# Linear attention stage: retrieval by gated queries summed in PSUM, y joined to the out-projection, mask work on two engines

## The chip, the cores and the metric

The kernel runs on the 8 cores of one Trainium2 chip. Each core takes one of the 8 batch rows (256 tokens of 128 features) through the same program; the cores exchange nothing. The time is the device time of the slowest core in microseconds (us).

Names of engines as the profile has them: PE is TensorE (matmuls; PEld its weight loads, that is the stationary operand), DVE is VectorE, ACT is ScalarE, POOL is GpSimd, SP is SyncE.

## The reference, cut to what matters

The network is a chain of six blocks on x: a feed-forward block (FFN), the linear attention block, the FFN again, a routed block, a latent attention block, and the routed block again. Only the linear attention block is touched. With y the layer norm of x, in one batch row:

```
H, dk, SEG, N = 16, 8, 32, 8                      # heads, head width, segment, segments
q, k, v  = rmsnorm(y) @ Wq.T, ... Wk.T, ... Wv.T
pq, pk   = elu(q) + 1, elu(k) + 1
S_chunk[n]      = sum over the tokens c of segment n of pk[c] (outer) v[c]     # per head 8x8
boundary[n]     = S_chunk[0] + ... + S_chunk[n]
inter[t]        = pq[t] @ (boundary[n(t)] - S_chunk[n(t)])
intra[t]        = sum over c <= t in the segment of (pq[t].pk[c]) v[c]
denom[t]        = pq[t] . (sum of pk up to t) + 1e-6
attn_out        = ((inter + intra) / denom) @ Wo.T
gates[t, 0..8]  = softmax([u[t].mean(y of segment n) if n < n(t), u[t].running mean]) / scaled
h_retrieved[t]  = sum over n of gates[t, n] * (pq[t] @ boundary[n])
block(y)        = gates[t, 8] * (y + attn_out) + h_retrieved
x               = x + block(y)
```

## The kernel before, in words

The program is written by hand in the order in which each engine is to run it, with semaphores between engines; there is no scheduler or planner. `lin_tensor`, `lin_scalar`, `lin_gpsimd` and `lin_vector` are the PE, ACT, POOL and DVE parts of the linear stage. The 256 tokens are two halves h = 0, 1 of 128. Seven boundary states are needed (NST = 7); the first half of the tokens needs three of them (FIRST - 1 = 3). All matmuls of the stage are fp32, and the profile records each as two PE instructions. PSUM has 8 banks of 512 fp32 columns.

The steps that matter, in their order:

- PE turns pq and pk to feature-major in bank 5; ACT copies them to `l_pqT` and `l_pkT` (lines 532 and 533).
- DVE makes four masked copies of the turned queries, `l_pqm` (line 577), so that one 32-row tile of PE can serve four heads; then the gate scores `l_sc` with their negated maximum `l_mx` (lines 580 and 582), the product `l_prod` for the denominator (line 585), and the block-diagonal states `l_state`, 7 x 128 columns (line 587). Meanwhile POOL builds `l_vs` from the values (line 549), and PE sums the segments (line 479). ACT exponentiates the gates (line 536).
- `scores(h)` (line 416) are 8 matmuls on 32x64 tiles of the PE array into banks 2 to 5; DVE multiplies them by a causal mask into `l_a` (line 594, `weigh_pairs`). `pairs(h)` (line 426) are 32 matmuls on 64x32 tiles with `l_a`; `carried(k)` (line 433) adds what comes from earlier segments. Both sum in banks 6 and 7.
- The retrieval: `retrieve` (line 407) multiplies a half's turned queries, as stationary operand, by all states at once (384 columns for h = 0; 512 + 384 for h = 1) into banks 0 and 1. DVE multiplies by the gates per token (line 600, `weigh_states`) and sums over the states: for h = 1 with one reduction (line 618), for h = 0 POOL does it (lines 554 and 555).
- The denominator goes through ACT (Ln, Exp of minus that: lines 540 and 542) and one correction step on DVE (lines 610, 613 and 614).
- The end: DVE multiplies the sums by the reciprocal (line 623, `l_oT`), PE projects (line 510), DVE adds gate x y to the retrieved part (line 626), adds that to x (line 628), and adds gate x projection to x (line 631).
- Behind it PE makes weights for a later stage (`latent_weights_tensor`, line 1251 on), then runs filler matmuls (`keep_warm`, line 289) until the next layer norm's y arrives and is turned (line 304). In the second FFN, PE also runs `latent_bias_tensor` (lines 1259 and 1260), whose first matmul has one column repeated 128 times as its stationary operand.

Of the kernel before, what the change touches and what calls it, by code (L numbers as in the profile page):

```python
# [12 lines left out]
ALU = mybir.AluOpType  # L13
# [136 lines left out]
def build(nc, x_in, w_in, c_in, out):  # L150
    with ExitStack() as ctx:
        def sb(name, shape, dt=F32):
            return ctx.enter_context(nc.sbuf_tensor(name, shape, dt))
# [206 lines left out]
        def mix_weights(act, step):  # L360
# [5 lines left out]
            for n, (name, mu) in enumerate((("wr", "mu_r"), ("wk", "mu_k"))):  # L366
# [23 lines left out]
        LIN_SEMS = ("scaled mean qk vu m g_psum g sc_psum mcur qk_min exp pqk v pT_psum pqT pkT masked zc prod den_psum "  # L390
                                "mx gates gates_done segments states state scores0 scores1 a0 a1 ret_psum weighed "
                                "hret num rec oT out_psum")
# [9 lines left out]
        def retrieved(h):  # L402
            return banks[:, 0:(NST if h else FIRST - 1) * D]

        def retrieve(pe, h, first, last):

            return pe.matmul(retrieved(h)[:, first * D:last * D], l_pqT[:, h * P:(h + 1) * P], l_state[:, first:last, :],
                             start=True, stop=True)

        def lin_tensor(pe, S):  # L410
            def scores(h):
# [79 lines left out]
            pe.wait_ge(*S("state", 1))  # L491
            pe.wait_ge(*S("mx", 1))
            carried(1)
            retrieve(pe, 0, 0, FIRST - 1).then_inc(S["ret_psum"], 1)
            pe.wait_ge(*S("a0", 1))
            scores(1)

            pe.wait_ge(*S("weighed", 1))
            retrieve(pe, 1, 0, PER_BANK)
            retrieve(pe, 1, PER_BANK, NST).then_inc(S["ret_psum"], 1)  # L500
            pairs(0)
            pe.wait_ge(*S("a1", 1))

            carried(2)
            carried(3)
            pairs(1).then_inc(S["num"], 1)
            keep_warm(pe, bank[2], 3)
            pe.wait_ge(*S("oT", 1))
            for h in range(HALVES):
                ins = pe.matmul(bank[0][:, h * P:(h + 1) * P], l_oT[:, h * P:(h + 1) * P], w("l_o"), start=True, stop=True)  # L510
            ins.then_inc(S["out_psum"], 1)

        def lin_scalar(act, step, S):
            norm_scalar(act, S, 2)
# [13 lines left out]
            ins.then_inc(S["v"], 1)  # L528
            act.wait_ge(*S("g_psum", 1))
            act.activation(l_g[:], bank[7][:, 0:NSEG], ACT.Copy, scale=SCALE_L / SEG).then_inc(S["g"], 1)  # L530
            act.wait_ge(*S("pT_psum", 1))
            act.activation(l_pqT[:], bank[5][:, 0:T], ACT.Copy).then_inc(S["pqT"], 1)
            act.activation(l_pkT[:], bank[5][:, T:2 * T], ACT.Copy).then_inc(S["pkT"], 1)
            act.wait_ge(*S("mx", 1))
            for h in range(HALVES):
                ins = act.activation(l_eg[:, h, :], l_sc[:, h, :], ACT.Exp, bias=l_mx[:, h:h + 1], accum_out=l_sum[:, h:h + 1])
            ins.then_inc(S["gates"], 1)

            act.wait_ge(*S("den_psum", 1))
            act.activation(l_ln[:], bank[1][:, 0:T], ACT.Ln, bias=c("eps")).then_inc(S["rec"], 1)  # L540
            act.wait_ge(*S("rec", 1))
            act.activation(l_raw[:], l_ln[:], ACT.Exp, scale=-1.0).then_inc(S["rec"], 1)

        def lin_gpsimd(pool, S):
            step = pool_step
            pool.wait_ge(*S("v", 1))
            for h, n0, n1 in ((0, 0, FIRST), (1, FIRST, NST)):
                n = n1 - n0
                ins = pool.tensor_tensor(l_vs[:, n0:n1, :].rearrange("p n (k v) -> p n k v", v=LK),
                                         values_of(h).unsqueeze(1).to_broadcast([P, n, LH, LK]),  # L550
                                         c("upto")[:, 0:n].unsqueeze(2).unsqueeze(3).to_broadcast([P, n, LH, LK]), ALU.mult)
            ins.then_inc(S["segments"], 1)
            pool.wait_ge(*S("weighed", 1))
            step.then(pool.tensor_tensor(l_part[:], l_ret[:, NST, :], l_ret[:, NST + 1, :], ALU.add))
            pool.tensor_tensor(l_hret[:, 0, :], l_part[:], l_ret[:, NST + 2, :], ALU.add).then_inc(S["hret"], 1)

        def lin_vector(dve, step, S):
            norm_vector(dve, step, S, [(1e-6, 0.0)])
# [14 lines left out]
                dve.wait_ge(*S("exp", h + 1))  # L573
                dve.tensor_tensor(l_pqk[:, h, :], l_e[:, h, :], l_q1[:, h, :], ALU.max).then_inc(S["pqk"], 1)
            dve.wait_ge(*S("pqT", 1))
            for n in range(COPIES):
                dve.tensor_scalar(l_pqm[:, n, :], l_pqT[:], c("strips")[:, n:n + 1], None, ALU.mult).then_inc(S["masked"], 1)

            dve.wait_ge(*S("sc_psum", 1))
# [17 lines left out]
            def weigh_states(h):  # L597
                n, at = (NST, 0) if h else (FIRST - 1, NST)
                dve.wait_ge(*S("ret_psum", h + 1))
                dve.tensor_tensor(l_ret[:, at:at + n, :], retrieved(h).rearrange("p (n d) -> p n d", d=D),  # L600
                                  l_gates[:, h, 0:n].unsqueeze(2).to_broadcast([P, n, D]), ALU.mult).then_inc(S["weighed"], 1)
# [6 lines left out]
            dve.wait_ge(*S("gates_done", 1))  # L608
            dve.wait_ge(*S("rec", 1))
# [12 lines left out]
            num = banks[:, 6 * 512:8 * 512].rearrange("p (k c) -> p k c", k=P // CHUNK)[:, :, 0:P].rearrange("p k (h q) -> p k h q", h=HALVES)  # L622
            dve.tensor_tensor(chunks(l_oT[:]), num, chunks(l_rec[:]), ALU.mult).then_inc(S["oT"], 1)
            dve.wait_ge(*S("hret", 1))
            for h in range(HALVES):
# [3 lines left out]
            dve.wait_ge(*S("out_psum", 1))  # L629
            for h in range(HALVES):  # L630
                ins = dve.scalar_tensor_tensor(x[:, h, :], bank[0][:, h * P:(h + 1) * P], l_gates[:, h, NSEG:NSEG + 1], x[:, h, :],
                                               ALU.mult, ALU.add)
            ins.then_inc(S["x_done"], 1)
            dve.wait_ge(*S("x_done", 1))
# [974 lines left out]
```

## Time and profile before

| | us |
|---|---|
| median of 3 runs (187.15 to 187.17) | 187.16 |
| the profiled execution, device time | 187.1 |
| its span (slowest core, core 6; the cores lie from 184.3 to 185.3) | 185.3 |
| PE busy | 166.8 (90%) |
| DVE busy | 123.4 (67%) |
| ACT busy | 76.6 (41%) |
| POOL busy | 21.0 (11%) |

The times in the profile count from the start of core 6's span. The linear stage lies at about 17.9 to 35.5 us; what the change touches begins at 22.7. The granted TensorE clock is 1.000 on all eight cores, which is the 2.4 GHz level. All eight cores show the stage with the same durations to about 0.02 us, shifted as a whole. A line of the timeline is: start, time, engine, line and operation, out<-in with tile and shape, xcount for merged instructions, and in brackets how long the engine was idle before and what released it.

### The profile page before, as it was taken

The page shows a single profiled execution, that of the slowest core. Times are in us where ns is not written, and L with a number is a line of the kernel's source. Part 1 is how long each engine was busy: PE and PEld are TensorE (multiplying, and loading weights), DVE is VectorE, ACT ScalarE, POOL GpSimd, SP SyncE. Part 2 cuts the span into 40 slices and gives each one's busy share as a digit, 9 for nine tenths or more (in the row PEclk, how much of TensorE's full clock was granted, in tenths as well). Part 3 has the DMA queues.
Part 4 walks back from the last instruction along what each step waited for, and adds up shares of the span by engine and source line. Part 5 has one row for each costly group of instructions (what it writes and reads, how often), then busy time and mean ns, then how long its engine had stood idle before and what let it go on. Part 6 is the DMA issues. An engine that isn't in the chain of part 4 may idle for free.

```text
span 185.3 us, 3973 instructions; the slowest of 8 cores (184.3 to 185.3 us)
## 1 busy us (share of the span) xinstructions
PE 166.8 (90%) x1566; PEld 107.7 (58%) x1566; DVE 123.4 (67%) x447; ACT 76.6 (41%) x202; POOL 21.0 (11%) x56
## 2 busy tenths in 40 slices
PE   0798988999999999988897999989999999988984
PEld 0596735766475646637575355556665755553852
DVE  0428599847889999954644765311898999995361
ACT  2644630154543555404424535471353436342360
POOL 8030302000001020007001000000000102000600
DMA  6997000000000000000000000000000000000000
GB/s 135 258 319 273 6 4 4 0 0 2 4 0 4 2 0 4 0 0 4 0 0 0 4 2 0 4 0 2 0 0 4 5 0 4 0 2 0 4 0 28
DMA packets 1427, 4.97 MB, mean 27 GB/s; under 512 B 128, under 2 KB 896, under 8 KB 1280
## 3 DMA queue, kind: packets, MB, share of 16 engines
q1 hardware_dynamic: 1264, 4.52, 8.2%
q10 hardware_dynamic: 144, 0.20, 0.6%
q8 instruction: 12, 0.20, 0.4%
q14 instruction: 7, 0.06, 0.1%
HBM read 4.59 MB, written 0.13 MB: 25 GB/s over the span
## 4 chain that ended last, share of the span: by engine, by line
PE 45%; DVE 43%; issue 5%; ACT 3%; DMA 2%; POOL 0%; SPq 0%; DVEq 0%; ACTq 0%
DVE r_part L1151 20%; PE bank L289 7%; PE bank L1317 4%; DVE g_mx L1112 4%; PE bank L712 4%; PE bank L1292 3%; PE bank L294 3%; PE bank L1334 2%; DMA c_sb<-c_dram 2%; PE bank L304 2%; DVE g_oT L1119 1%; DVE a_mx L1443 1%; DVE l_a L594 1%; PE bank L886 1%; PE bank L902 1%
## 5 line engine op out<-in xcount | busy, mean ns | idle before, releaser
L1151 DVE SCALAR_TENSOR_TENSOR r_part<-r_e,r_level,c_sb 2x256 f32<-2x256 f32 x94 | 44.4, 472 | 3.0
L289 PE MATMUL bank<-c_sb 128*128 128x256 f32 x104 | 28.7, 409 | 5.3 <-DMA c_sb<-c_dram 4.9
L289 PEld LDWEIGHTS bank<-c_sb 128*128 128x128 f32 x104 | 19.0, 201 | 9.3 <-DMA c_sb<-c_dram 4.9
L294 PE MATMUL bank<-identb 128*128 128x512 bf16 x78 | 22.7, 381 | 1.6 <-DVE r_part L1151 0.3
L1443 DVE TENSOR_REDUCE a_mx<-bank 128x2 f32<-128x512 f32 x16 | 10.3, 686 | 5.9 <-PE bank L1292 5.9
L294 PEld LDWEIGHTS bank<-identb 128*128 128x128 bf16 x78 | 6.6, 98 | 9.9 <-DVE r_part L1151 4.9
L1387 ACT ACTIVATE wide<-bank 128x512 f32<-128x512 f32 x16 | 8.9, 596 | 6.3 <-PE bank L1321 6.3
L281 ACT ACTIVATE rs_l<-mean_var,c_sb 128x2 f32<-128x2 f32 x6 | 1.8, 296 | 20.7 <-DVE mean_var L237 20.7
L1292 PE MATMUL bank<-a_km,l_a 64*128 64x512 f32 x32 | 9.6, 623 | 0.5 <-DVE a_km L1439 0.5
L1317 PE MATMUL bank<-l_a,a_km 64*128 64x256 f32 x64 | 9.5, 389 | 0.5 <-ACT a_mT L1381 0.5
L1087 POOL TENSOR_TENSOR g_mb<-g_mx,c_sb 128x8 bf16<-128x8 f32 x4 | 1.4, 362 | 70.7 <-DVE g_mx L1112 70.7
L984 ACT ACTIVATE g_p<-bank 128x768 f32<-128x768 f32 x8 | 6.5, 811 | 5.0 <-PE bank L745 5.0
L1112 DVE TENSOR_REDUCE g_mx<-bank 128x4 f32<-128x768 f32 x8 | 7.6, 954 | 0.8 <-PE bank L728 0.6
L1317 PEld LDWEIGHTS bank<-l_a,a_km 64*128 64x128 f32 x64 | 5.2, 186 | 4.9 <-ACT a_mT L1381 1.8
L712 PE MATMUL bank<-g_zT,w_sb 128*128 128x256 f32 x32 | 7.4, 386 | 0.4 <-ACT g_zT L1011 0.4
L712 PEld LDWEIGHTS bank<-g_zT,w_sb 128*128 128x128 f32 x32 | 5.9, 190 | 2.2 <-ACT g_zT L1011 1.4
L739 PE MATMUL bank<-g_q,g_k 64*64 64x192 f32 (+1 forms) x128 | 6.9, 309 | 0.0
L1151 DVE DVE_READ_ACCUMULATOR r_part<-r_e,r_level,c_sb 2x1 f32 x94 | 6.7, 71 | 0.0
L752 PE MATMUL bank<-g_p,g_v 128*32 128x192 f32 x128 | 5.9, 326 | 0.0
L234 DVE BATCH_NORM_STATS2 stats<-x 128x6 f32<-128x128 f32 x12 | 2.9, 285 | 4.3 <-DMA c_sb<-c_dram 4.1
L728 PE MATMUL bank<-g_k,g_q 64*64 64x192 f32 (+1 forms) x128 | 5.7, 305 | 0.0
L309 ACT ACTIVATE yT<-bank 128x256 f32<-128x256 f32 x6 | 2.3, 386 | 7.4 <-PE bank L304 7.4
(291 smaller groups left out, 321.6 us busy)
## 6 DMA issues: line engine op xcount, KB each, us to landing
w_sb<-w_dram SPq DMA_DIRECT2D x1, 2374.5 KB, 16.1
c_sb<-c_dram SPq DMA_DIRECT2D x1, 884.0 KB, 8.3
w_sb<-w_dram SPq DMA_DIRECT2D x1, 385.0 KB, 16.6
w_sb<-w_dram SPq DMA_DIRECT2D x1, 384.5 KB, 8.9
w_sb<-w_dram ACTq DMA_DIRECT2D x1, 193.0 KB, 3.3
c_sb<-c_dram SPq DMA_DIRECT2D x1, 129.0 KB, 3.7
x<-x_dram SPq DMA_DIRECT2D x1, 128.0 KB, 3.5
out_dram<-x SPq DMA_DIRECT2D x1, 128.0 KB, 1.8
```

What stands on the lines that cost most here:

```text
L289: pe.matmul(to[:, 0:T], ident, c_sb[:, 0:T], start=True, stop=True)
L294: pe.matmul(to[:, :], identb[:], identb[:].unsqueeze(1).to_broadcast([P, 4, P]), start=True, stop=True)
L712: ins = pe.matmul(to[:, j * T:(j + 1) * T], w_sb[:, at:at + P], g_zT[:], start=True, stop=True)
L739: pe.matmul(bank[first + j][cells, at:at + hi - lo], g_k[rows, pair, wd * WIN:(wd + 1) * WIN], g_q[rows, pair, lo:hi], start=True, stop=Fa ...
L752: ins = pe.matmul(to[u * E_COLS:(u + 1) * E_COLS, h * WIN:h * WIN + KEYS], stationary(h, u), g_p[:, 2 * s + u // 2, u % 2, h * KEYS:(h + 1 ...
L984: act.activation(g_p[:, pair, :, :], two_banks(TURNED_AT[pair])[:, :, 0:SPAN], ACT.Exp).then_inc(S["p"], 1)
L1112: dve.tensor_reduce(g_mx[:, s, :, :, i].rearrange("p h j -> p j h"), two_banks(SCORES_AT[pair])[:, :, 0:SPAN].rearrange("p j (h k) -> p j ...
L1151: ins = dve.scalar_tensor_tensor(r_part[:], r_e[:, 0:T], level, c("share", ROUTES).to_broadcast([ROUTES, T]), ALU.min, ALU.mult, accum_out ...
L1292: pe.matmul(bank[SCORES_IN[i % len(SCORES_IN)]][:, :], a_f[rows_of(g), 0, h * P:(h + 1) * P], a_km[rows_of(g), 2 * r:2 * r + 2, :], start= ...
L1317: pe.matmul(bank[TURNED_IN[n]][:, s * T:(s + 1) * T], a_km[rows_of(g), 2 * r + s, k * P:(k + 1) * P], a_f[rows_of(g), 0, :], start=True, s ...
L1387: act.activation(a_pT[:, i % PROBS, :, :].rearrange("p s t -> p (s t)"), bank[TURNED_IN[i]][:, :], ACT.Exp)\
L1443: dve.tensor_reduce(a_mx[:, r, h, g, :], bank[SCORES_IN[i % len(SCORES_IN)]].rearrange("p (s k) -> p s k", s=2), AX_X, ALU.max, negate=Tru ...
```

## The change

Four edits, all in the linear stage.

1. Retrieval. The gates are applied to the queries instead of the results. PE spreads each gate column over the 128 partitions (a matmul whose stationary operand is one column of `l_gates` repeated 128 times, moving operand the identity), DVE multiplies that by the turned queries into `l_gq` (`weigh_queries`, in place of `weigh_states`), and PE multiplies each of the ten blocks by its state and sums in bank 2 (`retrieve`). The reduction on DVE and the two sums on POOL are gone.
2. y enters bank 3 by two identity matmuls ahead of the out-projection, which is then accumulated there; the gate x y step on DVE is gone, and so are the three fillers that stood there. x takes the retrieved sum directly from PSUM.
3. Two of the four masks are made by ACT instead of DVE.
4. The denominator plus 1e-6 is copied by ACT instead of DVE; its sign is folded into the correction step, which becomes a SCALAR_TENSOR_TENSOR. On DVE the gates are now made ahead of the first `weigh_pairs` instead of behind it.

On PE, from the denominator matmul to the out-projection (`l_pqm` masked queries, `l_pqT` turned queries, `l_a` masked scores, `l_v` values; `c_sb` are constants, here the identity in L431 and L517). Before:

```order
L489 MATMUL bank<-l_prod,c_sb 128x256
L433 MATMUL bank<-l_pqT,l_state 128x64
L407 MATMUL bank<-l_state,l_pqT 128x384
L416 MATMUL bank<-l_pqm,l_pkT 64x256 x8
L407 MATMUL bank<-l_state,l_pqT 128x512
L407 MATMUL bank<-l_state,l_pqT 128x384
L426 MATMUL bank<-l_a,l_v 32x64 x32
L433 MATMUL bank<-l_pqT,l_state 128x64 x2
L426 MATMUL bank<-l_a,l_v 32x64 x32
L289 MATMUL bank<-c_sb 128x256 x3
L510 MATMUL bank<-w_sb,l_oT 128x128 x2
```

The same stretch of PE in the changed kernel:

```order
L497 MATMUL bank<-l_prod,c_sb 128x256
L426 MATMUL bank<-l_pqT,l_state 128x64
L431 MATMUL bank<-c_sb,l_gates 128x128 x3
L409 MATMUL bank<-l_pqm,l_pkT 64x256 x8
L431 MATMUL bank<-c_sb,l_gates 128x128 x7
L419 MATMUL bank<-l_a,l_v 32x64 x32
L426 MATMUL bank<-l_pqT,l_state 128x64 x2
L419 MATMUL bank<-l_a,l_v 32x64 x32
L439 MATMUL bank<-l_state,l_gq 128x128 x3
L517 MATMUL bank<-y,c_sb 128x128 x2
L439 MATMUL bank<-l_state,l_gq 128x128 x7
L521 MATMUL bank<-w_sb,l_oT 128x128 x2
```

The retrieval matmuls (L407) are replaced by as many columns of gate spreading (L431), and where three fillers stood there are twelve matmuls of 128 columns ahead of the projection.

On DVE, from the states to the second `weigh_pairs`, before:

```order
L587 TENSOR_TENSOR l_state<-bank,c_sb 128x896
L594 TENSOR_TENSOR l_a<-bank,c_sb 128x1024
L605 RECIPROCAL l_inv<-l_sum 128x2
L606 TENSOR_TENSOR l_gates<-l_eg,l_inv 128x18
L610 TENSOR_SCALAR l_den<-bank 128x256
L600 TENSOR_TENSOR l_ret<-bank,l_gates 128x384
L613 TENSOR_TENSOR l_fix<-l_den,l_raw 128x256
L614 SCALAR_TENSOR_TENSOR l_rec<-l_fix,l_raw 128x256
L594 TENSOR_TENSOR l_a<-bank,c_sb 128x1024
```

And in the changed kernel:

```order
L600 TENSOR_TENSOR l_state<-bank,c_sb 128x896
L617 RECIPROCAL l_inv<-l_sum 128x2
L618 TENSOR_TENSOR l_gates<-l_eg,l_inv 128x18
L607 TENSOR_TENSOR l_a<-bank,c_sb 128x1024
L613 TENSOR_TENSOR l_gq<-bank,l_pqT 128x384
L624 SCALAR_TENSOR_TENSOR l_fix<-l_den,l_raw 128x256
L625 SCALAR_TENSOR_TENSOR l_rec<-l_fix,l_raw 128x256
L607 TENSOR_TENSOR l_a<-bank,c_sb 128x1024
```

The two small gate instructions (L605, L606) moved ahead of the first `l_a`, and the copy of the denominator (L610) is no longer there.

The diff, cut to its core:

```
@@ shapes and PSUM places @@
-        def retrieve(pe, h, first, last):
-            return pe.matmul(retrieved(h)[:, first * D:last * D], l_pqT[:, h * P:(h + 1) * P], l_state[:, first:last, :], ...)
+        def gated(h):
+            return banks[:, 0:(NST if h else FIRST - 1) * D].rearrange("p (n t) -> p n t", t=P), (slice(0, NST) if h else slice(NST, NST + FIRST - 1))
@@ lin_tensor @@
+            def spread_gates(h):
+                for n in range(NST if h else FIRST - 1):
+                    ins = pe.matmul(gated(h)[0][:, n, :], l_gates[:, h, n:n + 1].to_broadcast([P, P]), ident, start=True, stop=True, ...)
+                ins.then_inc(S["spread_gates"], 1)
+            def retrieve(h):
+                at, states = gated(h)[1].start, NST if h else FIRST - 1
+                pe.wait_ge(*S("weighed", h + 1))
+                for n in range(states):
+                    ins = pe.matmul(bank[2][:, h * P:(h + 1) * P], l_gq[:, at + n, :], l_state[:, n, :], start=h + n == 0, stop=n == states - 1, ...)
+                if h:
+                    ins.then_inc(S["hret"], 1)
...
             carried(1)
-            retrieve(pe, 0, 0, FIRST - 1).then_inc(S["ret_psum"], 1)
+            pe.wait_ge(*S("gates_done", 1))
+            spread_gates(0)
             pe.wait_ge(*S("a0", 1))
             scores(1)
+            pe.wait_ge(*S("den", 1))
             pe.wait_ge(*S("weighed", 1))
-            retrieve(pe, 1, 0, PER_BANK)
-            retrieve(pe, 1, PER_BANK, NST).then_inc(S["ret_psum"], 1)
+            spread_gates(1)
             pairs(0)
...
             pairs(1).then_inc(S["num"], 1)
-            keep_warm(pe, bank[2], 3)
+            retrieve(0)
+            for h in range(HALVES):
+                pe.matmul(bank[3][:, h * P:(h + 1) * P], ident, y[:, h, :], start=h == 0, stop=False, ...)
+            retrieve(1)
             pe.wait_ge(*S("oT", 1))
             for h in range(HALVES):
-                ins = pe.matmul(bank[0][:, h * P:(h + 1) * P], l_oT[:, h * P:(h + 1) * P], w("l_o"), start=True, stop=True)
+                ins = pe.matmul(bank[3][:, h * P:(h + 1) * P], l_oT[:, h * P:(h + 1) * P], w("l_o"), start=False, stop=h == HALVES - 1, ...)
@@ lin_scalar @@
+            act.wait_ge(*S("pqT", 1))
+            for n in (2, 3):
+                act.activation(l_pqm[:, n, :], l_pqT[:], ACT.Copy, scale=c("strips")[:, n:n + 1]).then_inc(S["masked"], 1)
...
             act.activation(l_ln[:], bank[1][:, 0:T], ACT.Ln, bias=c("eps")).then_inc(S["rec"], 1)
+            act.activation(l_den[:], bank[1][:, 0:T], ACT.Identity, bias=c("eps")).then_inc(S["den"], 1)
@@ lin_gpsimd @@
-            pool.wait_ge(*S("weighed", 1))
-            step.then(pool.tensor_tensor(l_part[:], l_ret[:, NST, :], l_ret[:, NST + 1, :], ALU.add))
-            pool.tensor_tensor(l_hret[:, 0, :], l_part[:], l_ret[:, NST + 2, :], ALU.add).then_inc(S["hret"], 1)
@@ lin_vector @@
-            for n in range(COPIES):
+            for n in (0, 1):
                 dve.tensor_scalar(l_pqm[:, n, :], l_pqT[:], c("strips")[:, n:n + 1], None, ALU.mult).then_inc(S["masked"], 1)
...
-            weigh_pairs(0)
             dve.wait_ge(*S("gates", 1))
             (reciprocal and l_gates as before)
-            step.then(dve.tensor_scalar(l_den[:], bank[1][:, 0:T], 1e-6, -1.0, ALU.add, ALU.mult))
-            weigh_states(0)
+            weigh_pairs(0)
+            weigh_queries(0)
+            dve.wait_ge(*S("den", 1))
             dve.wait_ge(*S("rec", 2))
-            step.then(dve.tensor_tensor(l_fix[:], l_den[:], l_raw[:], ALU.mult))
+            step.then(dve.scalar_tensor_tensor(l_fix[:], l_den[:], -1.0, l_raw[:], ALU.mult, ALU.mult))
             step.then(dve.scalar_tensor_tensor(l_rec[:], l_fix[:], 2.0, l_raw[:], ALU.add, ALU.mult))
             weigh_pairs(1)
-            weigh_states(1)
-            dve.wait_ge(*S("weighed", 2))
-            step.then(dve.tensor_reduce(l_hret[:, 1, :], l_ret[:, 0:NST, :].rearrange("p n d -> p d n"), AX_X, ALU.add))
+            weigh_queries(1)
...
             dve.wait_ge(*S("hret", 1))
-            for h in range(HALVES):
-                ins = dve.scalar_tensor_tensor(l_hret[:, h, :], y[:, h, :], l_gates[:, h, NSEG:NSEG + 1], l_hret[:, h, :], ALU.mult, ALU.add)
-            step.then(ins)
-            step.then(dve.tensor_tensor(x[:], x[:], l_hret[:], ALU.add))
+            xs = x[:].rearrange("p t d -> p (t d)")
+            step.then(dve.tensor_tensor(xs, xs, bank[2][:, 0:T], ALU.add))
             dve.wait_ge(*S("out_psum", 1))
```

## Rows read from the trace of the kernel before

**Rows 1.** The page, its first line.
```profile
span 185.3 us, 3973 instructions; the slowest of 8 cores (184.3 to 185.3 us)
```
**Rows 2.** Busy times in the linear stage: stretch, length, PE, PEld, DVE, ACT, POOL.
```profile
17.90:35.50 17.60, 15.82 (x244) 10.70 (x244) 15.16 (x34) 4.87 (x17) 2.91 (x4) 1.00 0.02 6
```
**Rows 3.** The chain that ended last, in order of time: start, length, what.
```profile
31.67 1.73 DVE l_hret L618
...
34.86 0.62 DVE x L631 x2
```
**Rows 4.** Timeline of DVE in the stage: start, length, instruction.
```profile
24.30 0.16 DVE L580 TENSOR_TENSOR l_sc<-bank,c_sb 128x16 f32<-128x16 f32 x1
...
24.92 1.08 DVE L587 TENSOR_TENSOR l_state<-bank,c_sb 128x896 f32<-128x896 f32 x1
25.91 1.21 DVE L594 TENSOR_TENSOR l_a<-bank,c_sb 128x1024 f32<-128x1024 f32 x1
...
27.23 0.18 DVE L606 TENSOR_TENSOR l_gates<-l_eg,l_inv 128x18 f32<-128x18 f32 x1
...
27.90 0.56 DVE L600 TENSOR_TENSOR l_ret<-bank,l_gates 128x384 f32<-128x384 f32 x1
...
34.40 0.42 DVE L628 TENSOR_TENSOR x<-x,l_hret 128x256 f32<-128x256 f32 x1
```
**Rows 5.** Timelines of short windows: the masks on DVE beside POOL.
```profile
22.72 0.86 DVE L577 TENSOR_SCALAR l_pqm<-l_pqT,c_sb 128x256 f32<-128x256 f32 x1 [1.31 <-ACT l_pqT L532]
22.61 0.83 POOL L549 TENSOR_TENSOR l_vs<-l_v,c_sb 128x384 f32<-128x384 f32 x1
...
23.51 0.60 DVE L577 TENSOR_SCALAR l_pqm<-l_pqT,c_sb 128x256 f32<-128x256 f32 x2
```
**Rows 6.** Timeline of ACT in the stage.
```profile
22.59 0.38 ACT L533 ACTIVATE l_pkT<-bank 128x256 f32<-128x256 f32 x1
...
25.19 0.19 ACT L536 ACTIVATION_READ_ACCUMULATOR l_eg<-l_sc,l_mx 128x1 f32 x1
```
**Rows 7.** Timeline of PE in the stage.
```profile
23.98 0.27 PE L479 MATMUL bank<-l_vs,l_pqk 128*32 128x96 f32 x4
24.43 0.69 PE L416 MATMUL bank<-l_pqm,l_pkT 32*64 32x256 f32 x16 [0.18 <-DVE l_pqm L577]
25.05 0.48 PE L489 MATMUL bank<-l_prod,c_sb 128*128 128x256 f32 x1
...
27.18 0.69 PE L416 MATMUL bank<-l_pqm,l_pkT 32*64 32x256 f32 x16
28.51 1.77 PE L407 MATMUL bank<-l_state,l_pqT 128*128 128x512 f32 x4 [0.64 <-DVE l_ret L600]
30.21 0.86 PE L426 MATMUL bank<-l_a,l_v 64*32 64x64 f32 x64
...
32.38 1.56 PE L289 MATMUL bank<-c_sb 128*128 128x256 f32 x6
33.90 0.71 PE L510 MATMUL bank<-w_sb,l_oT 128*128 128x128 f32 x4
```
**Rows 8.** Matmuls of 128 columns in a stream: PE, then PEld in the next FFN.
```profile
19.01 0.61 PE L445 MATMUL bank<-l_wv,yT 128*128 128x128 f32 x4
19.46 0.61 PE L445 MATMUL bank<-w_sb,yT 128*128 128x128 f32 x4
...
40.57 0.30 PEld L327 LDWEIGHTS bank<-f_w,yT 128*128 128x128 f32 x2
40.79 0.30 PEld L1259 LDWEIGHTS bank<-w_sb,a_bkv 128*128 128x128 f32 x2
41.22 0.29 PEld L1260 LDWEIGHTS bank<-w_sb,c_sb 1*128 1x128 f32 x2
```
**Rows 9.** Timeline behind the stage: fillers, and y turned.
```profile
35.70 1.99 PE L289 MATMUL bank<-c_sb 128*128 128x256 f32 x8
...
37.98 0.58 PE L304 MATMUL bank<-c_sb,y 128*128 128x128 f32 x2 [0.29 <-DVE y L265]
```

More of the change, by code:

```diff
@@ L382, in build @@
         l_state = sb("l_state", [P, NST, D])
-        l_ret = sb("l_ret", [P, NST + FIRST - 1, D])
-        l_hret = sb("l_hret", [P, HALVES, D])
-        l_part = sb("l_part", [P, D])
+        l_gq = sb("l_gq", [P, NST + FIRST - 1, P])
         l_prod, l_den, l_ln, l_raw, l_fix, l_rec, l_oT = (
@@ L389, in build @@
         l_v = sb("l_v", [P, HALVES * LH * VSTEP])
-        LIN_SEMS = ("scaled mean qk vu m g_psum g sc_psum mcur qk_min exp pqk v pT_psum pqT pkT masked zc prod den_psum "
-                                "mx gates gates_done segments states state scores0 scores1 a0 a1 ret_psum weighed "
-                                "hret num rec oT out_psum")
+        LIN_SEMS = ("scaled mean qk vu m g_psum g sc_psum mcur qk_min exp pqk v pT_psum pqT pkT masked zc prod den_psum den "
+                                "mx gates gates_done segments states state scores0 scores1 a0 a1 spread_gates:2 weighed:2 "
+                                "hret num rec:2 oT out_psum")
         def values_of(h):
@@ L400, in score_cells @@
                 .rearrange("p r (n q) -> p r n q", n=COPIES)
-        def retrieved(h):
-            return banks[:, 0:(NST if h else FIRST - 1) * D]
-        def retrieve(pe, h, first, last):
-            return pe.matmul(retrieved(h)[:, first * D:last * D], l_pqT[:, h * P:(h + 1) * P], l_state[:, first:last, :],
-                             start=True, stop=True)
+        def gated(h):
+            return banks[:, 0:(NST if h else FIRST - 1) * D].rearrange("p (n t) -> p n t", t=P), (slice(0, NST) if h else slice(NST, NST + FIRST - 1))
         def lin_tensor(pe, S):
@@ L434, in carried @@
                           start=True, stop=False, skip_group_check=True)
+            def spread_gates(h):
+                for n in range(NST if h else FIRST - 1):
+                    ins = pe.matmul(gated(h)[0][:, n, :], l_gates[:, h, n:n + 1].to_broadcast([P, P]), ident, start=True, stop=True,
+                                    skip_group_check=True)
+                ins.then_inc(S["spread_gates"], 1)
[3 more added lines that the diff above has]
+                for n in range(states):
+                    ins = pe.matmul(bank[2][:, h * P:(h + 1) * P], l_gq[:, at + n, :], l_state[:, n, :],
+                                    start=h + n == 0, stop=n == states - 1, skip_group_check=True)
+                if h:
+                    ins.then_inc(S["hret"], 1)
             turn_y(pe, S, 5)
@@ L506, in lin_tensor @@
             pairs(1).then_inc(S["num"], 1)
-            keep_warm(pe, bank[2], 3)
+            retrieve(0)
+            for h in range(HALVES):
+                pe.matmul(bank[3][:, h * P:(h + 1) * P], ident, y[:, h, :], start=h == 0, stop=False, skip_group_check=True)
+            retrieve(1)
             pe.wait_ge(*S("oT", 1))
             for h in range(HALVES):
-                ins = pe.matmul(bank[0][:, h * P:(h + 1) * P], l_oT[:, h * P:(h + 1) * P], w("l_o"), start=True, stop=True)
+                ins = pe.matmul(bank[3][:, h * P:(h + 1) * P], l_oT[:, h * P:(h + 1) * P], w("l_o"), start=False, stop=h == HALVES - 1,
+                                skip_group_check=True)
             ins.then_inc(S["out_psum"], 1)
@@ L595, in weigh_pairs, with weigh_queries @@
                                   .to_broadcast([P, STRIPS, COPIES, CHUNK]), ALU.mult).then_inc(S[f"a{h}"], 1)
[L597 to L601, printed above, removed]
-            weigh_pairs(0)
+            def weigh_queries(h):
+                cells, at = gated(h)
+                dve.wait_ge(*S("spread_gates", h + 1))
+                dve.tensor_tensor(l_gq[:, at, :], cells, l_pqT[:, h * P:(h + 1) * P].unsqueeze(1).to_broadcast([P, at.stop - at.start, P]),
+                                  ALU.mult).then_inc(S["weighed"], 1)
             dve.wait_ge(*S("gates", 1))
@@ L607, in lin_vector @@
                .then_inc(S["gates_done"], 1)
-            dve.wait_ge(*S("gates_done", 1))
-            dve.wait_ge(*S("rec", 1))
-            step.then(dve.tensor_scalar(l_den[:], bank[1][:, 0:T], 1e-6, -1.0, ALU.add, ALU.mult))
-            weigh_states(0)
+            weigh_pairs(0)
+            weigh_queries(0)
+            dve.wait_ge(*S("den", 1))
             dve.wait_ge(*S("rec", 2))
-            step.then(dve.tensor_tensor(l_fix[:], l_den[:], l_raw[:], ALU.mult))
+            step.then(dve.scalar_tensor_tensor(l_fix[:], l_den[:], -1.0, l_raw[:], ALU.mult, ALU.mult))
             step.then(dve.scalar_tensor_tensor(l_rec[:], l_fix[:], 2.0, l_raw[:], ALU.add, ALU.mult))
             weigh_pairs(1)
-            weigh_states(1)
-            dve.wait_ge(*S("weighed", 2))
-            step.then(dve.tensor_reduce(l_hret[:, 1, :], l_ret[:, 0:NST, :].rearrange("p n d -> p d n"), AX_X, ALU.add))
+            weigh_queries(1)
             dve.wait_ge(*S("num", 1))
@@ L624, in lin_vector @@
             dve.wait_ge(*S("hret", 1))
+            xs = x[:].rearrange("p t d -> p (t d)")
+            step.then(dve.tensor_tensor(xs, xs, bank[2][:, 0:T], ALU.add))
+            dve.wait_ge(*S("out_psum", 1))
+            dve.wait_ge(*S("gates_done", 1))
             for h in range(HALVES):
-                ins = dve.scalar_tensor_tensor(l_hret[:, h, :], y[:, h, :], l_gates[:, h, NSEG:NSEG + 1], l_hret[:, h, :], ALU.mult, ALU.add)
-            step.then(ins)
-            step.then(dve.tensor_tensor(x[:], x[:], l_hret[:], ALU.add))
-            dve.wait_ge(*S("out_psum", 1))
-            for h in range(HALVES):
-                ins = dve.scalar_tensor_tensor(x[:, h, :], bank[0][:, h * P:(h + 1) * P], l_gates[:, h, NSEG:NSEG + 1], x[:, h, :],
+                ins = dve.scalar_tensor_tensor(x[:, h, :], bank[3][:, h * P:(h + 1) * P], l_gates[:, h, NSEG:NSEG + 1], x[:, h, :],
                                                ALU.mult, ALU.add)
```

## The prediction, made before the changed kernel was run

> **What bounds the kernel now.** I read the page first, then the busy times of the stage, then the chain that ended last, and only then the timelines of single engines. The page gives a span of 185.3 us [rows 1]; the profiled execution took 187.1, so 1.8 lie outside the span, and it stands 0.06 under the median of 187.16. All of the change lies in the linear stage, 17.6 us in which PE is busy 15.82 and DVE 15.16 [rows 2]. Neither has much to spare, so work taken from one and given to the other can make the other the bound. The chain says which it is today: it runs on DVE, through the 1.73 us reduction, to the last update of x at 34.86, which lasts 0.61 and so ends the stage at 35.47 [rows 3]. PE meanwhile runs fillers from 32.38 and starts the out-projection at 33.90 [rows 7]. The question is thus not what DVE saves but when PE, with twelve more real matmuls behind the pairs, ends its own row. I follow the times of core 6; a step's new time is its old one plus its shift.
>
> **Masks.** The group of four masks takes 1.66 us, 0.415 each, but its pieces differ: the first starts at 22.72 and takes 0.86, and the second and third start at 23.51 and end at 24.11, 0.60 for two [rows 5]. POOL's multiplication runs from 22.61 to 23.44 beside the first one [rows 5]. The instruction behind the four starts at 24.30 [rows 4], so from 23.51 three masks take 0.79, 0.26 each. Two masks fewer are worth 2 x 0.26 = 0.52 on DVE, and not 2 x 0.415 = 0.83. The Trainium skill, page SBUF — State Buffer, section Who interferes with whom, says that a VectorE tensor_scalar in a two-port mode and a GpSimd instruction exclude each other and the later one waits out the whole other. By that rule the first mask stays long, and the trace agrees with its 0.86 us against 0.26; were the masks all alike, the gain would be 0.83.
> ACT makes its two masks from about 22.88: its copy at 22.59 takes 0.38 [rows 6], so two more end at about 23.6 and at the latest, one after the other behind it, at 22.97 + 0.76 = 23.73. Nobody waits for them, since `scores(0)` stands behind PE's segment sums, which end at 23.98 + 0.27 = 24.25 [rows 7]. The gate exponentials on ACT ended at 25.38 [rows 6]; they follow `l_mx`, so they come by 24.86, before DVE asks for them.
> `l_state` moves from 24.92 [rows 4] to 24.40, still behind the 24.25 of the segment sums.
>
> **Gates ahead of the first l_a.** The reciprocal and `l_gates` (0.18 long at 27.23, with the reciprocal just ahead [rows 4]) are about 0.31 together, an estimate: 0.18 from start to start for the one, 0.13 until an independent instruction can follow the other. They delay `l_a` h=0, which moves from 25.91 [rows 4] by -0.52 + 0.31 = -0.21 to 25.70, and ends at 26.91. PE's `scores(1)`, at 27.18 [rows 7], starts at 26.97.
>
> **PE from there.** Before, PE waited until 28.51 for the gated results [rows 7]. The copy of the denominator is gone from DVE, so `weigh_queries(0)` (384 columns from PSUM, 0.56 like line 600 [rows 4]) follows `l_a` directly and ends at 26.84 + 0.56 = 27.40. Its input, three spread gates, is made between the states (25.48) and about 26.7: `carried(1)` starts at 25.53, and the three follow it. So the wait for `weighed` no longer ends last; the end of `scores(1)` does. The denominator matmul followed `scores(0)` after 25.05 - 24.43 = 0.62 [rows 7]. With that, `spread_gates(1)` starts at 26.97 + 0.62 = 27.59, 0.92 earlier than the old 28.51.
> A stream of 128-column fp32 matmuls whose stationary operand changes each time takes (19.46 - 19.01)/2 = 0.225, and 40.79 - 40.57 = 0.22 in the next FFN [rows 8]; I take 0.2225. Is a stationary operand of one repeated column dearer? The two loads of line 1259 are of that kind and take 0.30, as the two of line 327 do [rows 8]: no. From 40.79 to 41.22, where the shape of the tile changes, it is 0.43 instead of 0.22 [rows 8]: a change of tile shape costs 0.2. So `spread_gates(1)` takes 7 x 0.2225 + 0.19 = 1.75 until `pairs(0)` can start, against 30.21 - 28.51 = 1.70 before [rows 7]. `pairs(0)` moves to 29.34, 0.87 earlier.
> `pairs(0)`, `carried`, `pairs(1)` are unchanged: 32.38 - 30.21 = 2.17 [rows 7], if `l_a` h=1 comes in time. DVE: correction 27.32 to 28.20 (two steps of about 0.44), `l_a` h=1 28.24 to 29.45, `weigh_queries(1)` (896 columns, 1.08 like line 587 [rows 4]) to about 30.47. PE needs `l_a` h=1 after `pairs(0)`, whose records last 0.86 [rows 7], so at about 30.1, and the gated queries at 32.6. Both come in time, with 0.7 and 2.1 to spare. That spare 2.1 is where the removed reduction (1.73) goes: it is cover now, not gain.
> The pairs end at 29.34 + 2.17 = 31.51 (32.38 before). Then come 3 + 2 + 7 = 12 matmuls, 12 x 0.2225 = 2.67, in place of fillers: the out-projection starts at 34.18, 0.28 later than the old 33.90. Before, it took 0.71 from a standing start [rows 7]; in a stream it is 0.61 [rows 8], so it ends at 34.79.
>
> **The last steps.** The retrieved sum is complete about 0.16 behind the last start, as a stream of four records lasts 0.61 while the next starts after 0.45 [rows 8]: 34.34. The addition to x starts at 34.38, takes 0.42 as before [rows 4], and the last update can start at 34.84, just behind the projection's 34.79. Before it started at 34.86 [rows 3]. The stage ends at 35.45 against 35.47: **-0.02**. PE's followers (weights for the latent stage, fillers) start 0.28 later; the fillers ran from 35.70 and PE then idled 0.29 until y at 37.98 [rows 9]. The fillers' issue ends 0.2 before their last result, so this idle time covers the shift; without that cover it would cost up to 0.3.
>
> **Sum.** 187.1 - 0.02 = 187.1 us for the profiled execution, and the same against the median. That is no change: 0.2% is 0.37 us, about what a measurement of this kernel can tell.
>
> **Bounds of what the trace does not show.** Pitch of the 19 matmuls behind `scores(1)` (7 + 3 + 2 + 7): at best 0.214, from the 896 columns of line 407, (1.70 - 0.20)/7 [rows 7], giving -0.16; at worst 0.30, a pair of whole loads [rows 8], giving +1.47. The real stream is the nearest row, so 0.2225. Time from `scores(1)` to the next matmul: 0.43 if the change of tile shape cost nothing there, 0.69 if the record must end [rows 7]: -0.19 to +0.07. Masks and gate order: from 0 to -0.52 at `l_a`, where I have -0.21: +0.21 to -0.31, as every shift of `l_a` h=0 reaches the end one for one. POOL's two sums overlapped DVE's corrections and are gone; at most 0.15 there, in slack. The sum of the good ends is about -0.7 (186.5), of the bad ends without the pitch's far end about +0.3.
>
> **The rivals.**
> A, PE pays more (slower). Each new matmul loads a new full-width stationary operand, and part of the load is not hidden. For it speaks that no row has twelve in one stream with freshly written operands; against it both streams [rows 8]. It gives +0.37 us from a pitch of 0.242 on, and about 187.8 at 0.26 (19 x 0.0375 = +0.71). The Trainium skill, page TensorE: Matmul & The Clock Gate, section The mechanism, says that a weight load overlaps running matmuls only where their row groups differ; all of these use all rows. In rows, that is a full load before each of two passes, 0.22 more per matmul, 19 x 0.22 = +4.2, or 191.3. Line 445's stream, with all rows and 0.225, contradicts this, so it has 1 chance in 100.
> B, PE gets ahead (faster). The spread matmuls start as soon as the score tiles have been issued, `l_state` and `l_a` gain the whole 0.52, or the pitch is 0.214. Then the projection starts near 33.7 and the stage ends 0.4 to 0.6 earlier: 186.6. For it speaks that all these shifts go one for one into a PE row that waits for nothing; against it that the addition of the retrieved sum (0.46 with its step) stands at the end of DVE, whichever engine is early.
> C, the DVE bound stays and the change gains what DVE loses. Removed there are the reduction (1.73 [rows 3]), the masks (0.52), and two more steps over 256 columns (gate x y, the denominator), at 0.42 to 0.6 each by the 256 columns of line 628 [rows 4]: about 3.3 us, which would give 183.8. Against it is PE's row: from `l_a` h=0 to the projection it has no wait left and 12 matmuls more. 2 in 100.
>
> **Chances.** Forecast (PE's row takes the place of the reduction, within 0.3 us) 60 in 100; A 18, the page's rule in it; B 20; C 2. The likeliest time is 187.1, the range 186.5 to 187.7: the lower end is the sum of the good ends, the upper a pitch near 0.25. Faster by over 0.2%: B, C and the fringe of the forecast, 0.23. Slower: A and a fringe of the forecast, 0.17. Within 0.2%: 0.60.
>
> **What the profile of the changed kernel would show.** Masks right: `l_state` starts 1.68 us after the first mask (2.20 before), and that first mask still takes 0.86. Order right: `l_a` h=0 ends 0.2 earlier. PE bound right: no idle PE between `scores(1)` and the out-projection, DVE idle about 1 us ahead of `l_oT` and over 2 us ahead of the addition to x. Pitch right: twelve matmuls in 2.67. The prediction is wrong if the stage's end, measured from the first mask (12.75 us now, 22.72 to 35.47), moves by over 0.37.

## The result, and the profile after

The changed kernel is slower: 187.98 us (median of 5) against 187.16, a ratio of 1.0043 with a 95% interval of 1.0024 to 1.0062. Timed once more beside the experiments it gave 188.03 against 187.15, ratio 1.0038 (1.0019 to 1.0058). One of the five executions took 201.18 us, with a lower granted clock on two cores (0.86 instead of 1.00), and some executions of several kernels below were slow in the same way: the ratios and intervals, and the medians from the experiments on, leave these out. The forecast was 187.1 with a range up to 187.7: wrong, on the slow side.

The page of the changed kernel, its first lines; the profiled execution took 187.76 us:

```profile
span 185.9 us, 4031 instructions; the slowest of 8 cores (184.7 to 185.9 us)
...
PE 168.0 (90%) x1598; PEld 110.8 (60%) x1598; DVE 120.1 (65%) x441; ACT 77.6 (42%) x205; POOL 19.8 (11%) x54
```

DVE lost 3.3 us of work (123.4 before), PE gained 1.2, and the span grew by 0.6 [rows 1]. The busy times of the linear stage (columns: stretch, length, then PE, PEld, DVE, ACT, POOL with their counts) show the same exchange, to be set beside [rows 2]:

```profile
17.97:36.06 18.09, 16.87 (x275) 13.61 (x274) 11.92 (x28) 5.90 (x20) 1.83 (x2) 1.00 0.02 7
```

PE is busy in 16.87 of 18.09 us, DVE in 11.92 (15.16 of 17.60 before). DVE has 6 us of idle time in the stage, and the stage is half a microsecond longer. The chain that ended last says why (start, length, what):

```profile
24.03 0.04 DVE l_mx L595
24.06 0.45 issue
24.51 0.42 DVE l_prod L598
24.94 1.00 DVE l_state L600
...
26.22 1.15 DVE l_a L607
27.36 0.04 issue
27.41 0.69 PE bank L409 x16
28.10 1.76 PE bank L431 x14
29.86 0.79 PE bank L419 x53
30.64 0.59 PE bank L426 x4
31.23 0.79 PE bank L419 x53
32.02 0.86 PE bank L439 x6
32.89 0.45 PE bank L517 x4
33.33 1.56 PE bank L439 x14
34.90 0.46 PE bank L521 x4
35.36 0.04 DVEq L637
35.39 0.06 issue
35.45 0.62 DVE x L639 x2
```

Before, the chain of this stretch lay on DVE, with the reduction in it [rows 3]. Now it is PE without a break from 27.41 to 35.36. Ahead of that stands something that was in no forecast: 0.45 us of "issue" in front of `l_prod`, in which DVE waited for nothing that the profile shows. The chain counts them from the start of `l_mx`; behind the end of `l_mx` the engine stands idle for 0.31 us of them, as the timeline has it.

The timeline gives the starts, to be compared with [rows 4, 5, 7]. The slowest core is now core 1, whose first mask starts at 22.79 (22.72 before):

```profile
22.79 1.12 DVE L590 TENSOR_SCALAR l_pqm<-l_pqT,c_sb 128x256 f32<-128x256 f32 x2 [1.31 <-ACT l_pqT L544]
...
22.92 0.91 ACT L548 ACTIVATE l_pqm<-l_pqT,c_sb 128x256 f32<-128x256 f32 x2
...
23.83 0.16 DVE L593 TENSOR_TENSOR l_sc<-bank,c_sb 128x16 f32<-128x16 f32 x1
24.03 0.17 DVE L595 TENSOR_REDUCE l_mx<-l_sc 128x2 f32<-128x18 f32 x1
...
24.51 0.42 DVE L598 TENSOR_TENSOR l_prod<-bank,l_pqT 128x256 f32<-128x256 f32 x1 [0.31 <-issue]
24.85 1.08 DVE L600 TENSOR_TENSOR l_state<-bank,c_sb 128x896 f32<-128x896 f32 x1
...
31.95 0.74 PEld L439 LDWEIGHTS bank<-l_state,l_gq 128*128 128x128 f32 x6
...
32.06 0.42 DVE L632 TENSOR_TENSOR l_oT<-bank,l_rec 128x256 f32<-128x256 f32 x1 [1.07 <-PE bank L419]
...
33.06 1.64 PEld L439 LDWEIGHTS bank<-l_state,l_gq 128*128 128x128 f32 x14
...
34.62 0.53 PEld L521 LDWEIGHTS bank<-w_sb,l_oT 128*128 128x128 f32 x4
34.73 0.61 PE L521 MATMUL bank<-w_sb,l_oT 128*128 128x128 f32 x4
34.93 0.42 DVE L635 TENSOR_TENSOR x<-x,bank 128x256 f32<-128x256 f32 x1 [2.45 <-PE bank L439]
35.45 0.61 DVE L639 SCALAR_TENSOR_TENSOR x<-bank,l_gates,x 128x128 f32<-128x128 f32 x2
```

One length serves from here on: **the stage, from the start of the first mask to the end of the last update of x**. Before it is 35.47 - 22.72 = 12.75 us, after 35.45 + 0.61 - 22.79 = 13.27: +0.52. Read core by core from the traces it is 12.74 to 12.76 before and 13.26 to 13.27 after, on all eight cores; in the changed kernel's second profile it is 13.28 to 13.30. From the first turn of y behind the stage to the end of the program both kernels take 147.3 to 147.4 on nearly every core. So in the traces the change acts in the stage alone, by +0.52 us. That is a ratio of 1.0028, which lies in both intervals. Between the medians lie 0.82 us, and 0.88 the second time; where the other 0.3 lies is not shown. The two profiled executions (187.1 and 187.76) differ by 0.66. A likely place for scatter is ahead of the stage: the time to the first mask differs between cores by about a microsecond in both kernels (21.7 to 22.7 us before and 21.6 to 22.8 after), and the slowest core sets the time.

### The profile page after: what moved, and what is told of

Read it like the earlier page. It is cut to its first block, busy times and chain, and to the rows that moved or that the text cites. A ratio compares the mean times of both kernels' runs of the same rounds, so it can differ in the third digit from the quotient of the medians.

```text
span 185.9 us, 4031 instructions; the slowest of 8 cores (184.7 to 185.9 us)
## 1 busy us (share of the span) xinstructions
PE 168.0 (90%) x1598; PEld 110.8 (60%) x1598; DVE 120.1 (65%) x441; ACT 77.6 (42%) x205; POOL 19.8 (11%) x54
## 4 chain that ended last, share of the span: by engine, by line
PE 49%; DVE 39%; issue 5%; ACT 3%; DMA 2%; POOL 0%; SPq 0%; DVEq 0%; ACTq 0%
DVE r_part L1159 20%; PE bank L289 7%; PE bank L1325 4%; DVE g_mx L1120 4%; PE bank L720 4%; PE bank L1300 3%; PE bank L294 3%; PE bank L1342 2%; DMA c_sb<-c_dram 2%; PE bank L304 2%; DVE g_oT L1127 1%; DVE a_mx L1451 1%; PE bank L439 1%; PE bank L894 1%; PE bank L910 1%
## 5 line engine op out<-in xcount | busy, mean ns | idle before, releaser
L289 PE MATMUL bank<-c_sb 128*128 128x256 f32 x98 | 27.1, 410 | 5.4 <-DMA c_sb<-c_dram 5.0
L294 PE MATMUL bank<-identb 128*128 128x512 bf16 x78 | 22.7, 381 | 1.6 <-DVE r_part L1159 0.3
L289 PEld LDWEIGHTS bank<-c_sb 128*128 128x128 f32 x98 | 17.9, 201 | 9.1 <-DMA c_sb<-c_dram 5.0
```

The lines of the kernel that those rows point to most:

```text
L294: pe.matmul(to[:, :], identb[:], identb[:].unsqueeze(1).to_broadcast([P, 4, P]), start=True, stop=True)
```

## The experiments

The kernel before was timed beside each group of runs; its own median was 187.63 us in the first group and 187.15 in the second. The stage length is therefore the finer measure, and the ratio the check on it.

### Two more instructions at the start of VectorE's program

```
             step.then(dve.memset(yT[:, 0:1], 0.0))
+            dve.memset(l_junk[:, 0, 0:1], 0.0)
+            dve.memset(l_junk[:, 0, 1:2], 0.0)
```

> The changed kernel with two one-element memsets more at the start of VectorE's program, where it waits for the input. Nothing else moves. Measure: from the start of the first mask to the end of the last update of x, 12.75 us in the kernel before, 13.27 in the changed one. Theory F (the 0.31 us that VectorE stands still ahead of l_prod with no wait open comes from its instruction stream: a boundary in it that falls on that instruction and that no queued work covers): two instructions more move the boundary to an instruction with queued work ahead of it; the gap ahead of l_prod goes from 0.31 to under 0.05 us, l_state starts 1.7 instead of 2.06 us after the first mask, the stage takes 12.9 to 13.0, the kernel is 0.3 us faster than the changed one (187.6). Rival G (the gap belongs to what the other engines do at that moment, as the score matmuls or the gate exponentials): it stays 0.31 and the stage stays 13.27.

Measured: stage 12.87 us (12.86 to 12.87 on eight cores), ratio to the kernel before 0.9995 (0.9969 to 1.0021). The gap is gone, as DVE's timeline shows:

```profile
22.95 1.12 DVE L590 TENSOR_SCALAR l_pqm<-l_pqT,c_sb 128x256 f32<-128x256 f32 x2 [1.31 <-ACT l_pqT L544]
...
24.19 0.17 DVE L595 TENSOR_REDUCE l_mx<-l_sc 128x2 f32<-128x18 f32 x1
24.28 0.41 DVE L598 TENSOR_TENSOR l_prod<-bank,l_pqT 128x256 f32<-128x256 f32 x1
24.61 1.08 DVE L600 TENSOR_TENSOR l_state<-bank,c_sb 128x896 f32<-128x896 f32 x1
```

`l_prod` follows `l_mx` by 0.09, as before the change, and `l_state` starts 1.66 behind the first mask instead of 2.06. Two one-element memsets over 20 us earlier, while DVE waits for its input, took 0.40 us out of the stage. PE's score matmuls and ACT's exponentials start where they did (1.45 and 1.44 us behind the first mask), so rival G falls.

### All four masks on VectorE again

```
-            act.wait_ge(*S("pqT", 1))
-            for n in (2, 3):
-                act.activation(l_pqm[:, n, :], l_pqT[:], ACT.Copy, scale=c("strips")[:, n:n + 1]).then_inc(S["masked"], 1)
...
-            for n in (0, 1):
+            for n in range(COPIES):
```

> The changed kernel with all four masks on VectorE again; the rest of the change stays. Theory F: the queued masks cover the gap, l_prod starts 1.86 us and l_state 2.19 us after the first mask as in the kernel before; l_a of the first half is 0.13 to 0.16 us later than in the changed kernel, and the stage takes 13.4. So sharing the masks was worth 0.15 and not the 0.52 of the two masks. Rival G: the gap is there again behind four masks, and the stage takes 13.7 to 13.8.

Measured: stage 13.39 us (13.39 on seven cores, 13.38 to 13.39 on all), ratio 1.0016 (0.9998 to 1.0034). DVE's timeline has no gap:

```profile
22.46 1.65 DVE L587 TENSOR_SCALAR l_pqm<-l_pqT,c_sb 128x256 f32<-128x256 f32 x4 [1.31 <-ACT l_pqT L544]
...
24.32 0.41 DVE L595 TENSOR_TENSOR l_prod<-bank,l_pqT 128x256 f32<-128x256 f32 x1
24.65 1.08 DVE L597 TENSOR_TENSOR l_state<-bank,c_sb 128x896 f32<-128x896 f32 x1
```

`l_state` starts 2.19 behind the first mask, so sharing the masks brought 13.39 - 13.27 = 0.12 us. Beside the run before it this adds up: two masks fewer are worth 2.19 - 1.66 = 0.53, as the prediction had it (0.52), and the gap took 0.40 of it back. Four masks also move the stream behind them by two instructions, as the memsets did, so this run can't tell whether the queued masks hide the gap, as was expected, or the shift alone removes it.

### y added by VectorE

```
-            for h in range(HALVES):
-                pe.matmul(bank[3][:, h * P:(h + 1) * P], ident, y[:, h, :], start=h == 0, stop=False, ...)
...
+            for h in range(HALVES):
+                ins = dve.scalar_tensor_tensor(x[:, h, :], y[:, h, :], l_gates[:, h, NSEG:NSEG + 1], x[:, h, :], ALU.mult, ALU.add)
+            step.then(ins)
             dve.wait_ge(*S("num", 1))
```

> The changed kernel without the two identity matmuls that join y to the out-projection; VectorE adds gate x y to x while it waits for the pairs. Theory P (TensorE's own row sets the end of the stage from the second scores on): 2 x 0.2225 = 0.45 us less, the stage takes 12.8 to 12.85 and the kernel about 187.5. Rival D (VectorE still sets the end, and TensorE's matmuls lie beside it): two more VectorE instructions, 0.64 us, make it later, or no change: 13.3 to 13.9.

Measured: stage 12.83 us (to 12.84), 0.44 less than the changed kernel, ratio to the kernel before 1.0000 (0.9984 to 1.0016). The step that DVE got back lies in its idle time, and what follows the pairs on PE is ten matmuls in one row:

```profile
31.77 0.61 DVE L627 SCALAR_TENSOR_TENSOR x<-y,l_gates,x 128x128 f32<-128x128 f32 x2
...
32.81 2.50 PE L439 MATMUL bank<-l_state,l_gq 128*128 128x128 f32 x20
32.99 0.42 DVE L632 TENSOR_TENSOR l_oT<-bank,l_rec 128x256 f32<-128x256 f32 x1 [0.62 <-PE bank L419]
35.15 0.61 PE L519 MATMUL bank<-w_sb,l_oT 128*128 128x128 f32 x4
```

DVE does 0.61 us more and the stage is 0.44 us shorter: PE's row is the bound. Rival D falls.

### The first half's retrieval as before

One matmul of 384 columns in place of three spread gates, `weigh_states` on DVE, the two sums on POOL, and their addition to x by DVE ahead of `l_oT`:

```
-            spread_gates(0)
+            pe.matmul(banks[:, 0:(FIRST - 1) * D], l_pqT[:, 0:P], l_state[:, 0:FIRST - 1, :], start=True, stop=True).then_inc(S["spread_gates"], 1)
...
-            retrieve(0)
...
-            weigh_queries(0)
+            dve.tensor_tensor(l_ret[:], banks[:, 0:(FIRST - 1) * D]..., l_gates[:, 0, 0:FIRST - 1]..., ALU.mult).then_inc(S["weighed"], 1)
...
+            step.then(pool.tensor_tensor(l_part[:], l_ret[:, 0, :], l_ret[:, 1, :], ALU.add))
+            pool.tensor_tensor(l_hret[:], l_part[:], l_ret[:, 2, :], ALU.add).then_inc(S["hret0"], 1)
...
+            step.then(dve.tensor_tensor(x[:, 0, :], x[:, 0, :], l_hret[:], ALU.add))
```

> The changed kernel with the retrieval of the first half done as in the kernel before (one matmul of 384 columns with the states, weighed on VectorE, summed on GpSimd, added to x by VectorE while it waits for the pairs); the second half stays as changed. Theory P: three of the twelve matmuls behind the pairs are gone, 3 x 0.2225 = 0.67 us, the stage takes 12.6 and the kernel is about 0.65 us faster than the changed one, 187.3. Rival D: no gain, since VectorE has one addition more.

Measured: stage 12.61 to 12.62 us, 0.65 less than the changed kernel. What follows the pairs on PE is now nine matmuls, y's two and the second half's seven:

```profile
32.84 0.71 PE L517 MATMUL bank<-y,c_sb 128*128 128x128 f32 x4
...
33.38 1.73 PE L440 MATMUL bank<-l_state,l_gq 128*128 128x128 f32 x14
```

The ratio, 1.0011 (0.998 to 1.0041), can't tell 0.13 us from none. How far the stretch ahead of the stage can carry one execution off is seen in its profile: the first mask starts at 23.65 on the slowest core, 0.9 later than in either kernel's first profile.

### The combinations, and the changed kernel again

> The changed kernel as it is, timed again beside the two versions below. If the whole loss is the 0.52 us in the linear stage, its time is 0.3% above the kernel before (ratio 1.003, and the trace's stage 13.27 us from the first mask to the last update); if something outside the stage was lost as well (the first comparison had 0.82 us), the ratio stays at 1.004 to 1.005 and the stretch behind the stage is longer than 147.3 us.

Measured: 188.03 us, ratio 1.0038 (1.0019 to 1.0058), stage 13.28 to 13.30 us, and 147.3 to 147.5 behind it: nothing lost outside the stage that the trace can show. The first branch holds for the stage, though the ratio is nearer to the second; its interval takes in both.

The first combination has the three edits above and, for the last update,

```
-            dve.wait_ge(*S("out_psum", 1))
             dve.wait_ge(*S("gates_done", 1))
+            dve.wait_ge(*S("out_psum", 1))
```

> Four edits on the changed kernel together: two memsets at the start of VectorE's program, gate x y on VectorE, the first half's retrieval as before, and the wait for the gates ahead of the wait for the projection. Theory P with F: their gains add up, since all shorten TensorE's row: 0.40 + 0.44 + 0.65 + 0.06 = 1.55 us off 13.27, so the stage takes 11.7 and the kernel is about 1.0 us (0.55%) faster than the kernel before. Rival D: VectorE, with two steps more, becomes the bound again at some 12.3.

Measured: 186.49 us, ratio 0.9956 (0.9939 to 0.9973), stage 11.78 us on all cores. Three of the four gains add up, 13.27 - 0.40 - 0.44 - 0.65 = 11.78; the fourth, 0.06 for the order of two waits, is nil. The chain at its end shows the reason:

```profile
32.09 1.76 PE bank L440 x14
33.84 0.46 PE bank L519 x4
34.31 0.03 issue
34.33 0.05 DVEq L644
34.38 0.04 issue
34.43 0.62 DVE x L646 x2
```

The update waits for three semaphores; two of them are waited for by an instruction of their own in DVE's queue (DVEq), and this comes behind the projection in either order, with 0.10 us (changed kernel) or 0.14 (here) between the projection's end and the update.

The second combination also makes the gates behind the first `l_a` again, with the first half's retrieval in bank 6:

```
+            weigh_pairs(0)
             dve.wait_ge(*S("gates", 1))
             (reciprocal and l_gates)
-            weigh_pairs(0)
...
-            pe.wait_ge(*S("weighed", 1))
             spread_gates(1)
+            pe.wait_ge(*S("weighed", 1))
```

> The combination, and the gates made behind the first l_a again, as in the kernel before; the first half's retrieval goes to a part of bank 6 so that the spreading of the second half's gates need not wait for its weighing. Theory P: the first l_a and the second scores come 0.28 us earlier and all behind them: stage 11.4 us, 0.7% faster than the kernel before. Rival W: the gates now end behind the scores, and TensorE waits for them: stage 11.7 or more.

Measured: 185.75 us, ratio 0.9922 (0.9906 to 0.9938), stage 11.49 us (to 11.50), 0.29 less than the first combination. It beats both kernels: 0.8% under the kernel before, 1.2% under the changed one. Of the change it keeps the second half's retrieval, two masks on ACT and the denominator's copy on ACT. Its PE timeline has no idle time in front of the second scores or the spreading:

```profile
25.72 0.86 PE L503 MATMUL bank<-l_state,l_pqT 128*128 128x384 f32 x2
...
26.57 0.69 PE L410 MATMUL bank<-l_pqm,l_pkT 32*64 32x256 f32 x16
...
27.20 1.83 PE L432 MATMUL bank<-c_sb,l_gates 128*128 128x128 f32 x14
```

Rival W falls: the gates (DVE, to 26.81) end ahead of the scores.

### 64 more instructions

The two memsets of the first experiment, but 64 of them.

> The changed kernel with 64 one-element memsets at the start of VectorE's program (its first part may be later by that; only the stage is read). Theory F64 (the boundary comes every 64 instructions): it falls on l_prod again, with its 0.31 us, stage 13.27. Theory F128 (every 128, or one place alone): no gap ahead of l_prod, stage 12.87. Rival R (the two memsets helped in another way than by moving the stream): 12.87 with any number of them, and no gap anywhere else on VectorE.

Measured: stage 12.86 to 12.87 us and no gap ahead of `l_prod`. There is one gap in all of DVE's trace with the reason "issue", and it stands in the middle of the memsets, where DVE waits for nothing at all:

```profile
2.37 0.06 DVE L1551 MEMSET l_junk<- 128x1 f32 x1
2.81 0.06 DVE L1552 MEMSET l_junk<- 128x1 f32 x1 [0.38 <-issue]
2.85 0.06 DVE L1553 MEMSET l_junk<- 128x1 f32 x1
```

Counted in the trace by DVE's records from the first on (branches and waits of its own included), this memset has 59 records ahead of it, and `l_prod` in the changed kernel also has 59. So the gap belongs to a place in the instruction stream, and not to an instruction, a time or another engine. F64 and R fall (R had no gap anywhere). In the changed kernel the records 64, 128 and 256 further on start at most 0.04 us behind the end of the one before, so no repetition at these distances is seen; whether there is one elsewhere, or a hidden one, is open.

## Why the prediction was wrong, point by point

- **Which engine is the bound: right.** PE's row from the second scores to the projection sets the end. The chain shows it, and y added by DVE and the first half's retrieval as before show it by taking 0.44 and 0.65 us out of that row against 0.45 and 0.67 expected. DVE's saving of over 3 us went into its idle time (1.07 and 2.45 us ahead of `l_oT` and of the addition to x, about 1 and over 2 forecast). Rival C is out.
- **The pitch: right.** From the first weight load of the twelve matmuls to the projection's it took 2.67 us (31.95 to 34.62), as forecast; the chain, which counts from the end of the pairs to the end of the twelve, has 0.86 + 0.45 + 1.56 = 2.87, with the change of tile shape ahead of them in it. `spread_gates(1)` took 1.76 (1.75 forecast). Rival A and its page's rule are out: by the Trainium skill, page TensorE: Matmul & The Clock Gate, section The mechanism, weight loads over all rows overlap no running matmul, and here 14 of them in a row come every 0.11 us (33.06 to 34.62) beside the matmuls, so the measurement decides against it. (The prediction does not say which row its price of 0.22 us per matmul comes from; a pair of whole loads takes 0.30 in [rows 8].) Rival B is out too: the spreading starts 0.62 behind the scores and the pitch is 0.2225, both as forecast.
- **The masks: the term was right, its way to the end was not.** The first mask is long again and two fewer are worth 0.53 (0.52 forecast). The step that failed is "`l_state` moves from 24.92 [rows 4] to 24.40". It assumed that what stands behind the masks keeps its distance to them. In fact `l_prod` started 0.39 later than that, at the one place in DVE's stream where the engine stands still. Measured from the first mask (most cores; the slowest ones differ by 0.01 to 0.02), `l_state` moved 0.12 instead of 0.52, the first `l_a` came 0.16 later instead of 0.21 earlier, and PE's whole row with it. Size: 0.40 us, shown by the two memsets. With it the miss of the stage (13.27 against 12.73) adds up: 0.40, less 0.03 for gates that cost 0.28 and not 0.31, plus 0.11 and 0.06 from the two points below, is 0.54. Two masks fewer moved the stream by two instructions: in the kernel before, the same place lies on `l_mx`, the instruction ahead of `l_prod`. It lies there in every kernel that shows no gap at `l_prod` but the one with 64 memsets, whether four masks stand ahead (kernel before, all masks on VectorE) or two (two memsets, both combinations), and in all of them `l_mx` starts 0.03 to 0.04 us behind the instruction before it. So moving the place by two instructions is enough; that queued masks cover it is not shown, and why nothing is seen on `l_mx` stays open.
- **The out-projection: mis-sized by 0.11.** I took its end from the start of its weight loads. In a stream the matmul starts one load behind (34.62 and 34.73), while from a standing start both begin together, as at 33.90 in [rows 7]. The same 0.11 sits in the end of the retrieved sum.
- **The last update: mis-sized by 0.06.** The forecast let it start 0.04 behind the later of its inputs. The two inputs now end together, the projection at 35.34 and the addition to x at 35.35, and the extra wait instruction, which before had its semaphore long ahead of the addition's end, stands between them and the update: it ends at 35.40 and the update starts at 35.45. In the combinations, where the addition ends well ahead, the update is still 0.14 behind the projection. That this instruction costs it is read from the chain; an edit that would do without it was not tried.
- **The fillers behind the stage: right.** Turning y starts 2.51 us behind the last update in both kernels.
- **The gates ahead of the first `l_a`: right at 0.3 (0.28 measured), but the wrong thing to pay.** Putting them back behind it gave 0.29 us, together with the first half's retrieval in bank 6, by which the spreading of the second half's gates need not wait for its weighing.
- **Range and chances.** Forecast stage 12.73, measured 13.27. 187.1 + 0.54 is 187.6, inside the range; the other 0.3 between the two medians is not in the traced stage, and the range had no term for it, though the kernel before alone had medians from 187.15 to 187.63 in three comparisons.

## What to carry to other kernels

Work that leaves the bound engine is a gain only up to the row of the engine that takes it over: write out that row to its end, waits and all, before counting the saving; here a 1.7 us reduction was traded for 2.7 us of matmuls. Taking five of them back, as far as the idle engine could cover them, with two memsets and the gates in their old place, brought the stage from 13.27 to 11.49 us, against 12.75 before the change. An instruction removed also moves all that follow it in the engine's stream, and a place at which the engine stands still can so come to lie on the critical chain: look for "issue" gaps in the new trace. A stage whose length agrees on eight cores to 0.02 us settles what medians with 0.3 us of scatter can't.

## What the runs showed of the hardware

VectorE stands still once, for 0.31 to 0.39 us, ahead of the instruction with 59 records in front of it: `l_prod` (0.31 to 0.34 in the four profiles of the three kernels that kept the same count), a one-element memset (0.38 to 0.39 on the eight cores). Where `l_mx` has that place, in five kernels, nothing of it is seen. That it is the fetching of instructions is a guess; no run shows the fetch itself.
